# Layer 2's causal attention by pairs of batches in three units, on a Trainium2 core

## The edit

Layer 2 gets an attention of its own. It works on two batches at a time. The late queries (64 to 127) of both batches share the 128 partitions, 64 each, against all 128 keys: two units of 8 heads. The early queries (0 to 63) of both batches share the partitions against the first 64 keys only: one unit of 16 heads, each 64 wide. So a pair of batches has three units of 128x1024 where it had four. Each half-height score product is a matmul of its own, with 64 columns of the array. The probs-times-V products are 64 columns wide; those of the early unit take V from a copy (VE), in which the first 64 keys stand in both halves of the partitions, made by eight DMAs. The context of a pair is copied in one piece of 128x512. Every unit's transposes are evacuated in two halves, with a count for each bank. The sums of the Gram-Schmidt chain go to bank 7 in layer 2. The blocks of VP are ordered anew. Layer 1's attention computes as before. The diff, cut to its core:

```diff
...
+        VE = within(bias_flat, 4096, B, HU, 32)
...
-    c[:, C_CAUS:C_CAUS + 128] = np.where(np.tril(np.ones((n, n), bool)), 0.0, NEG)
+    causal = np.where(np.tril(np.ones((n, n), bool)), 0.0, NEG)
+    c[:, C_CAUS:C_CAUS + 128] = np.concatenate([causal[HS:], causal[HS:]])
+    c[:, C_EARLY:C_EARLY + HS] = np.concatenate([causal[:HS, :HS], causal[:HS, :HS]])
...
+            for g in range(NG):
+                sp.wait_ge(km_landed[g], 2 * HQ * 16)
+            sp.wait_ge(p_vm, 2 * NG)
+            for g in range(NG):
+                sp.wait_ge(p_v, NG + g + 1)
+                grp = slice(GB * g, GB * g + GB)
+                for h2 in range(2):
+                    sp.dma_start(VE[64 * h2:64 * h2 + 64, grp, :, :].rearrange("k b h e -> k b (h e)"),
+                                 VP[0:64, grp, HU * h2:HU * h2 + HU, :].rearrange("k b h e -> k b (h e)")).then_inc(ve_landed[g], 16)
...
-                pool.memset(vp6[:, :, h2, h2, DH:DH + 1], 1.0).then_inc(mask_set, 1)
+                pool.memset(VP[:, :, HU * h2:HU * h2 + HU, 16 * h2 + DH:16 * h2 + DH + 1], 1.0).then_inc(mask_set, 1)
...
-            def slot(l, b):
-                shift(NU * l + 2 * b, 2 * b % 4)
-                shift(NU * l + 2 * b + 1, (2 * b + 1) % 4)
-                gs_turn(GS * l + b)
-
             for b in range(B):
-                slot(0, b)
+                shift(2 * b, 2 * b % 4)
+                shift(2 * b + 1, (2 * b + 1) % 4)
+                gs_turn(b)
+
+            def shift_pair(p, j):
+
+                c = (3 * p + j) % 4
+                pool.wait_ge(c_add, 8 * p + (2, 4, 8)[j])
+                n = H if j == 2 else HU
+                probs = SE[:, c, :, :].rearrange("p a k -> p (a k)").rearrange("p (h k) -> p h k", h=n)
+                pool.tensor_tensor(probs, probs, MX[:, c, 0:n, None].to_broadcast([128, n, HU * S // n]), ALU.subtract).then_inc(c_sub, 1)
...
-            for b in range(B):
-                slot(1, b)
-                if b == 0:
+            for p in range(NP):
+                shift_pair(p, 0)
+                shift_pair(p, 1)
+                gs_turn(GS + 2 * p)
+                shift_pair(p, 2)
+                gs_turn(GS + 2 * p + 1)
+                if p == 0:
...
+                dots = P[:, 6 + k // GS, 256:256 + 2 * R].rearrange("p (m c) -> p m c", m=2)[:, :, 0:R - k]
...
+            def causal_attention():
+
+                def late_scores(p):
+
+                    if p % 2 == 0:
+                        pe.wait_ge(p_qf, NG + p // 2 + 1)
+                        pe.wait_ge(km_landed[p // 2], 2 * HQ * 16)
+                    pe.wait_ge(*((c_add, 8 * p) if p else (a_add, 2 * NU)))
+                    for k in range(4):
+                        rows = slice(32 * k, 32 * k + 32)
+                        for x in range(2):
+                            mm(P[HS * x:HS * x + HS, k, :], QF[rows, 2 * p + x, HS:S], KM[rows, 2 * p + x, :, :].rearrange("p j t -> p (j t)"),
+                               start=True, stop=True, skip_group_check=True).then_inc(c_qk, 1)
+
+                def early_scores(p):
+
+                    pe.wait_ge(c_add, 8 * p + 4)
+                    for k in range(4):
+                        rows = slice(32 * k, 32 * k + 32)
+                        for x in range(2):
+                            mm(P[HS * x:HS * x + HS, k, 0:HQ * HS], QF[rows, 2 * p + x, 0:HS], KM[rows, 2 * p + x, :, 0:HS],
+                               start=True, stop=True, skip_group_check=True).then_inc(c_qk, 1)
+
+                def transposes(v):
+                    if v == 0:
+                        pe.wait_ge(p_v, NG + 3)
+                    pe.wait_ge(c_exp, v + 1)
+                    for half in range(2):
+                        if v:
+                            pe.wait_ge(c_pT, 2 * v - 1 + half)
+                        for j in range(HQ):
+                            ins = tr(P[:, 4 + half, S * j:S * j + S], SE[:, v % 4, HQ * half + j, :], ident)
+                        ins.then_inc(c_T, 1)
+
+                def pv(v):
+
+                    p, j = v // 3, v % 3
+                    pe.wait_ge(c_pT, 2 * v + 2)
+                    if j == 0:
+                        if p:
+                            pe.wait_ge(c_cs, p)
+                        else:
+                            pe.wait_ge(p_v, 2 * NG)
+                    for x in range(2):
+                        b = 2 * p + x
+                        if j == 2:
+                            if v % 6 == 2 and x == 0:
+                                pe.wait_ge(ve_landed[p // 2], 2 * 16)
+                            for i in range(HU):
+                                at = 2 * S * x + S * (i // 4)
+                                ins = mm(P[32 * (i % 4):32 * (i % 4) + 32, 6, at:at + HS], VE[:, b, i, :],
+                                         pT[:, v % 2, i, HS * x:HS * x + HS], start=True, stop=True, skip_group_check=True)
+                        else:
+                            at = 2 * S * x + S * j + HS
+                            for h2 in range(2):
+                                for r in range(4):
+                                    ins = mm(P[32 * r:32 * r + 32, 6, at:at + HS], VP[:, b, HU * h2 + 4 * j + r, :],
+                                             pT[:, v % 2, 2 * r + h2, HS * x:HS * x + HS],
+                                             start=(h2 == 0), stop=(h2 == 1), skip_group_check=True)
+                    ins.then_inc(c_pv, 1)
+
+                def back(b):
+
+                    pe.wait_ge(c_cs, b // 2 + 1)
+                    pe.wait_ge(a_ctx, B + b)
+                    pe.wait_ge(gs_mask, min(2 * GS, GS + b + 4))
+                    for m in range(2):
+                        ins = tr(P[:, 7, S * m:S * m + S], cs[:, b % 2, S * m:S * m + S], ident)
+                    ins.then_inc(a_ct, 1)
+
+                for p in range(NP):
+                    late_scores(p)
+                    if p == 0:
+                        gs_dots(GS)
+                        values(1, 1)
+                        values(1, 2)
+                        early_scores(0)
+                        transposes(0)
+                        values(1, 3)
+                        gs_dots(GS + 1)
+                        continue
+                    transposes(3 * p - 2)
+                    if p >= 2:
+                        back(2 * p - 4)
+                    pv(3 * p - 3)
+                    gs_dots(GS + 2 * p)
+                    transposes(3 * p - 1)
+                    pv(3 * p - 2)
+                    early_scores(p)
+                    pv(3 * p - 1)
+                    transposes(3 * p)
+                    if p >= 2:
+                        back(2 * p - 3)
+                    gs_dots(GS + 2 * p + 1)
+
+                pe.wait_ge(c_add, 8 * NP)
+                turn_context(1, 0)
+                turn_context(1, 1)
+                transposes(NV - 2)
+                pv(NV - 3)
+                back(B - 4)
+                out_projection(1, 0)
+                transposes(NV - 1)
+                pv(NV - 2)
+                out_projection(1, 1)
+                back(B - 3)
+                turn_context(1, 2)
+                pv(NV - 1)
+                out_projection(1, 2)
+                back(B - 2)
                 back(B - 1)
...
-                    dst = VP[:, GB * g:GB * g + GB, :, :].rearrange("p b (r h2) (w e) -> p b r h2 w e", h2=2, w=2)[:, :, :, h2, h2, 0:DH]
-                    src = P[:, (7, 4, 5, 7)[g], :].rearrange("p (b r h2 e) -> p b r h2 e", b=GB, h2=2, e=DH)[:, :, :, h2, :]
+                    dst = VP[:, GB * g:GB * g + GB, HU * h2:HU * h2 + HU, 16 * h2:16 * h2 + DH]
+                    src = P[:, (7 - l, 4, 5, 7 - l)[g], :].rearrange("p (b r h2 e) -> p b r h2 e", b=GB, h2=2, e=DH)[:, :, :, h2, :]
...
+            def causal_attention():
+
+                def exps(v):
+                    act.wait_ge(c_sub, v + 1)
+                    af(SE[:, v % 4, :, :], SE[:, v % 4, :, :], ACT.Exp).then_inc(c_exp, 1)
+
+                def evac(v):
+                    if v >= 2:
+                        act.wait_ge(c_pv, v - 1)
+                    for half in range(2):
+                        act.wait_ge(c_T, 2 * v + half + 1)
+                        af(pT[:, v % 2, HQ * half:HQ * half + HQ, :].rearrange("p h k -> p (h k)"), P[:, 4 + half, :], ACT.Copy).then_inc(c_pT, 1)
+
+                values(1, 1)
+                values(1, 2)
+                exps(0)
+                gs_norm_of(GS)
+                evac(0)
+                values(1, 3)
+                exps(1)
+                for p in range(1, NP):
+                    gs_norm_of(GS + 2 * p - 1)
+                    exps(3 * p - 1)
+                    evac(3 * p - 2)
+                    gs_norm_of(GS + 2 * p)
+                    evac(3 * p - 1)
+                    exps(3 * p)
+                    exps(3 * p + 1)
+                    evac(3 * p)
+
+                out_projection(1, 0)
+                out_projection(1, 1)
```

(131 more changed lines are left out.)

204 lines of the change are left out of this document (85 added, 119 removed).

## The program it belongs to

```python
# x: [16, 128, 128], 16 heads of 8
h = layernorm(x, gamma1, beta1)
Q = (h @ Wq + bq).reshape(B, T, 16, 8).transpose(0, 2, 1, 3)   # K, V likewise
scores = jnp.einsum('bhqd,bhkd->bhqk', Q, K) / np.sqrt(8)
causal = jnp.tril(jnp.ones((T, T), dtype=bool))
scores = jnp.where(causal, scores, -jnp.inf)
attn = jax.nn.softmax(scores, axis=-1)
ctx = jnp.einsum('bhqk,bhkd->bhqd', attn, V)
x1 = x + ctx.reshape(B, T, C) @ Wo + bo
...
def gram_schmidt(X):            # of U and of V, 32 columns
    for i in range(r):
        q = Q[:, i] / (norm(Q[:, i]) + EPS)
        coeffs = q @ Q[:, i + 1:]
        Q = Q.at[:, i + 1:].add(-jnp.outer(q, coeffs))
```

## The kernel as it stood

| | |
|---|---|
| time, median of 3 runs | 333.19 us (332.38 to 334.11) |
| the profiled execution | 331.82 us, its span 330.0 us |
| PE matmuls busy | 298.5 us (90%) |
| ACT busy | 244.0 us (74%) |
| DVE busy | 235.1 us (71%) |
| POOL busy | 189.0 us (57%) |
| chain that ended last, by engine | PE 45%, POOL 22%, DVE 19%, ACT 6%, issue 5%, DMA 2% |
| exp of one unit on ACT (line 1018) | 1055 ns, 64 times |
| evacuation of one unit's transposes on ACT, whole (line 1030) | 1008 ns, 32 times |
| evacuation by halves (line 1027) | 594 ns a record, 64 times |

### One profiled run, no edit

The page is one execution under the profiler, slowest core; times in us unless marked ns, Lnnn a source line. Parts: engine busy times, 40 slices in busy tenths (PEclk is TensorE's granted clock), DMA queues, the critical chain, the costliest instruction groups (busy, mean ns, idle before and its releaser), DMA issues.

```text
span 330.0 us, 8893 instructions
## 1 busy us (share of the span) xinstructions
PE 298.5 (90%) x2985; PEld 208.0 (63%) x2985; DVE 235.1 (71%) x1484; ACT 244.0 (74%) x501; POOL 189.0 (57%) x236
## 2 busy tenths in 40 slices
PE   3998897799999999979999967999999999799995
PEld 2785455566566666847786554656666668476784
DVE  6585865878787787764286656988988867666265
ACT  6838748798999998965454467999999989654722
POOL 7870038888898989133120097989889880641000
PEclk9999999999999999999999979999999999999999
DMA  6999429999999800000000300000000000000012
GB/s 190 258 225 230 115 79 239 229 232 211 233 226 214 204 2 3 2 0 0 2 0 25 89 17 2 3 1 3 3 2 3 1 2 3 0 2 0 0 47 84
DMA packets 45037, 26.25 MB, mean 80 GB/s; under 512 B 2368, under 2 KB 43840, under 8 KB 44992
## 3 DMA queue, kind: packets, MB, share of 16 engines
q1 hardware_dynamic: 44704, 25.35, 35.6%
q10 hardware_dynamic: 288, 0.33, 0.3%
HBM read 20.95 MB, written 1.05 MB: 67 GB/s over the span
## 4 chain that ended last, share of the span: by engine, by line
PE 45%; POOL 22%; DVE 19%; ACT 6%; issue 5%; DMA 2%; SPq 0%; DVEq 0%; POOLq 0%; ACTq 0%
POOL WORK L386 16%; DVE WORK L1341 8%; PE P L763 8%; PE P L746 8%; PE P L603 6%; PE P L624 6%; PE P L649 3%; PE P L529 2%; DMA WORK<-in_x 2%; PE P L613 2%; DVE ST L1159 2%; PE P L710 1%; PE P L634 1%; DVE WORK L1229 1%; DVE V L1461 1%
## 5 line engine op out<-in xcount | busy, mean ns | idle before, releaser
L386 POOL TENSOR_TENSOR WORK<-WORK,MX 128x1024 f32<-128x1024 f32 x64 | 120.1, 1897 | 48.8 <-DVE MX L1341 48.3
L624 PEld LDWEIGHTS P<-CST,WORK 128*128 128x128 f32 x512 | 57.0, 142 | 25.7 <-issue 22.7
L624 PE MATMUL P<-CST,WORK 128*128 128x128 f32 x512 | 68.6, 277 | 3.9 <-ACT WORK L1018 2.7
L1341 DVE CUSTOM_DVE_ANT_0 WORK<-P,FS 128x128 f32<-128x128 f32 x256 | 56.5, 286 | 18.2 <-PE P L603 18.2
L1018 ACT ACTIVATE WORK<-WORK 128x1024 f32<-128x1024 f32 x64 | 67.5, 1055 | 1.1 <-POOL WORK L386 1.0
L1341 DVE CUSTOM_DVE_ANT_0 WORK<-P,CST 128x128 f32<-128x128 f32 x256 | 56.5, 286 | 14.0 <-PE P L603 14.0
L649 PE MATMUL P<-WORK,VP 128*32 128x128 f32 x1024 | 41.2, 279 | 2.8 <-DVE gcm L1324 2.8
L1341 DVE DVE_READ_ACCUMULATOR2_ANT MX<- 128x1 f32 x512 | 42.6, 83 | 0.0
L603 PE MATMUL P<-KM,QF 32*128 32x512 f32 x256 | 36.5, 640 | 1.6 <-DVE MX L1341 1.5
L1027 ACT ACTIVATE WORK<-P 128x512 f32<-128x512 f32 x64 | 34.7, 594 | 2.5 <-PE P L624 1.7
L1030 ACT ACTIVATE WORK<-P 128x1024 f32<-128x1024 f32 x32 | 32.3, 1008 | 3.2 <-PE P L624 3.2
(11 more groups left out here) (179 smaller groups left out, 541.3 us busy)
## 6 DMA issues: line engine op xcount, KB each, us to landing
FS<-in_fside_Bx16xSxS SPq DMA_DIRECT2D x64, 256.0 KB, 6.4
WORK<-in_x SPq DMA_DIRECT2D x4, 256.0 KB, 3.5
KM<-WORK SPq DMA_DIRECT2D x16, 64.0 KB, 1.9
WF<-in_w_ff SPq DMA_DIRECT2D x2, 512.0 KB, 7.1
KM<-FS SPq DMA_DIRECT2D x16, 64.0 KB, 1.9
out<-WORK SPq DMA_DIRECT2D x3, 256.0 KB, 2.3
WA<-in_w_attn SPq DMA_DIRECT2D x1, 512.0 KB, 5.9
V<-MSK SPq DMA_DIRECT2D x2, 256.0 KB, 6.7
```

The costliest lines, as they stand in the source:

```text
L386: pool.tensor_tensor(SE[:, c, :, :], SE[:, c, :, :], MX[:, c, :, None].to_broadcast([128, HU, S]), ALU.subtract).then_inc(a_sub, 1)
L624: ins = tr(P[:, 4 + half, S * j:S * j + S], SE[:, v % 4, HQ * half + j, :], ident)
L1341: ins = v.tensor_tensor_reduce(SE[:, c, hh, :], ps[:, j, :], bias, 1.0, -3.0e38, ALU.add, ALU.max, accum_out=MX[:, c, hh:hh + 1])
```

## Expected

A loop of about 8.6 us, not a busy engine, was to bound layer 2's pairs, taken as 8.9 us. Seven pairs save 7 x 1.1 = 8 us: 333.2 - 8 = 325 us, range 320 to 331.5.

## Measured

The edit saved 3.5% of the run time.

The changed kernel took 321.83 us, the median of 4 runs (320.03 to 322.77), against 333.21 us before: ratio 0.9652, 95% interval 0.9615 to 0.9689, 11.4 us less. The profiled execution has a span of 319.0 us, 11.0 less than before.

The account below looks back on a forecast made before the run.

Parts of the forecast that it names:

- No single engine bounds the stretch before: Layer 2's attention before the change: in 40 us PE is busy 35.9, ACT 36.4, POOL 34.7 and DVE 34.7 us.
- The removed work: Per pair in layer 2: POOL loses 1.90 us, ACT 1.06 plus about 0.9, PE 1.05, DVE about 1.1.
- The new score tiles overlap, PE needs about 8 us a pair: Layer 2's half-width score products expected to overlap as layer 1's 32x32 tiles do, PE needing about 8 us a pair.
- The way to slower: Score halves run one after the other, short V products cost like long ones: PE about 11 us a pair, 341 us; slower 0.07.
- A loop ends last, 8.6 us long: Layer 2, from the early rows' subtraction through to DVE's 16 short reductions, with semaphores: about 8.6 us a pair.
- 8.9 us a pair: Forecast period in layer 2, taken because the loop and ACT's list are both near 8.6 us; before, 10.0 us.
- The first pair and the tail bring about nothing: Only the seven pairs after the first save, 1.1 us each; the first pair and the tail save about nothing.

## Review

### Why the prediction was right, and where it was off

The prediction was 325 us with a range of 320 to 331.5; the kernel took 321.8. The way and the range held, the gain was under-sized: 8 us forecast, 11.4 measured.

**The main cause of the gain.** Three units instead of four take work off all four engines in every pair of batches. Before, three limits of nearly the same length stood behind each other in a pair, so relief of one engine ran into the next. This was shown on the kernel before, in its old arrangement, by leaving work out step by step. Half of every second subtraction taken from GpSimd (POOL) alone brought pairs of batches from 10.05 to 9.77 us apart and the time to 0.9949 of the kernel before; there ScalarE (ACT) was the limit, busy for 38.3 of 39.2 us with exps, evacuations and norms back to back. Half of those units' exps, transposes and evacuations taken away as well brought 9.74 us in the pairs, and 0.9899 in the time, because a third limit stood there: VectorE's (DVE's) 16 reductions of a batch and the 1.26 us until the next batch's scores, which go to the same four banks, could be read, 4.9 us a batch. Only with the reductions of every second unit halved too did the pair fall to 9.20 us and the time to 324.6 us, 0.9755 (0.9706 to 0.9803), 8.2 of the 11.4 us. TensorE's (PE's) relief was not tried apart from ACT's; PE was busy for 9.6 us of a pair before, so by its busy time it too had to be relieved to get to 9.20. The rest of the way, to 8.71 us a pair and 321.8 us, was not taken apart. The change also rearranges the work: the two half-height score products overlap, V products of half the width cost half, and the chain of waits (the pieces of work of which each releases the next) holds one whole subtraction in a pair, 1.90 us, where before it held two, 3.75 us. Which of these brings the rest is not shown.

**Point by point.**

- *No single engine bounds the stretch before.* It held. What was missed is that one of the limits had nothing to do with POOL and ACT: the forecast spoke of the engines' busy time for the kernel before and never asked how long reductions and scores alone take in turn. DVE is busy for 8.8 us of a pair, but it also waits for scores twice a pair, and together they were 9.7.
- *The removed work.* The terms held: the subtraction 1.90 us, the exp 1.06, a short reduction 0.15 us measured against an estimate of 0.15 and 0.22 for a long one.
- *The new score tiles overlap, PE needs about 8 us a pair.* The overlap held: the 16 records of a pair's late scores on 32x64 tiles ran for 1.11 us, the 8 of one batch on 32x128 tiles for 1.14. The Trainium skill, "TensorEngine Tiling (Array Packing)", section "Tiling Modes", lists 32x64 as eight tiles and says that tiles run weight loads and matmuls in parallel. By that rule, the trace agrees. The 8 us held too, at 7.9, but in part by luck. The forecast took 1.05 us of transposes off 9.0, a mean over a stretch with idle time in it; in four full pairs PE was busy for 9.6. What made up for it was not counted: scores of 1.8 us a pair instead of 2.3, and V products of 64 columns at 0.020 us a record against 0.040, 1.9 us a pair instead of 2.6. The way to slower rested on the opposite and so did not come about; by its own terms, scores 3.4 and V products 3.9 on top of that 9.0, it adds up to 10.4 us a pair and not to the 11 that it gave.
- *A loop ends last, 8.6 us long: early unit's subtraction, exp, evacuation, transposes, V products, early scores, short reductions.* The size was right and the name was half right. In the changed kernel the chain of waits runs through the Gram-Schmidt step instead (products on POOL, column sums on PE, their copy on DVE), 8.7 to 8.8 us a turn. With three of the four POOL products of that step left out in layer 2, the forecast loop did come to the top, at 8.57 us. The two are 0.14 us apart, so either name forecasts the same time. Moving DVE's copy of the step's sums behind the reductions made the pair 0.56 us longer, as ACT's norms wait for that copy and stand ahead of its evacuations.
- *8.9 us a pair.* It was 8.71. The 0.3 us on top of the loop, put there because ACT's list was taken for a limit of 8.6 us, was not needed: ACT was busy for 7.8. And the spacing before was put at 10.0, where it was 10.05 late in the stage and 10.14 over pairs 2 to 7. So a pair saved more than the 1.1 us of the forecast: pairs 2 to 7 start 50.70 us apart before and 43.63 after, 7.1 us for five periods.
- *The first pair and the tail bring about nothing.* This is the term that was mis-sized most, on both sides. The first pair alone fell from 12.99 to 9.24 us. The first two together fell from 23.15 to 19.02, 4.1 us for two periods that the forecast counted as little more than one. The kernel before lets its third batch's scores stand behind transposes and V products that have to wait; the changed one issues them first. With the second pair's scores put back behind them the changed kernel took 323.6 us, 1.8 more, and 0.7 us more for its first two pairs in the traces. But the granted clock stood at 0.50 for a part of the changed kernel's first pair and at 1.00 with the scores put back, so that 0.7 is the least, and two executions of the same code differ by 0.5 us there. How the 4.1 us divide between order and relief stays open. The last pair took 1.1 us less from its scores to its last reduction. Then the tail gave back 1.9 us: the contexts of the last two batches come as one, PE was left with a gap (0.69 of 2 us busy from 266 us on), and its granted clock stood at 0.50, which is 1.2 of 2.4 GHz, from 268 to 274 us. With the gap filled by transposes that nobody reads, the clock stayed at 1.00 and that part took 61.2 instead of 62.5 us. The Trainium skill, "TensorE: Matmul & The Clock Gate", section "What's actually happening", says that activity is what keeps the clock up and that without it the clock falls back to half. By that rule, the trace agrees. The change is not alone in it: with POOL alone relieved in the old arrangement the clock fell in the tail as well, and the tail took 62.1 us instead of 60.6.

In sum, by the traces: 7.1 us in pairs 2 to 7, 4.1 in the first two, 1.1 in the last, 0.6 ahead of layer 2, less 1.9 in the tail, 11.0 us of span.

**The evacuation in two halves.** The chain of waits holds only the first half of an evacuation, 0.59 us, before the transposes go on (as in the kernel with the shortened Gram-Schmidt step). What whole evacuations would cost here was not tried.

### What to carry to other kernels

When four engines are within a microsecond of the period, write down every loop in turn, the short ones first. Here ACT's own list was 9.8 us long and the plain exchange of scores and reductions over the same banks 9.7, both hidden under a loop of 10.05, and relief of POOL, and then of ACT and PE too, ran straight into them. A change that cuts a unit of work from all stages gets past all such loops at once. Count the first periods and the tail for themselves. Before two traces are compared there, look at the granted clock in the same stretch of both, and behind every gap that the change opens on PE.

### What the runs showed that was not expected

The products of one row group that go to different column halves, with different data moving through the same rows, overlapped fully: 16 records in 1.11 us on 32x64 tiles, 8 in 1.14 us on 32x128 tiles.

The same gap on PE does not always drop the clock. The gap of 58 to 60 us, in layer 1, stands in all these kernels. In the kernel before:

```profile
58.00:60.00 2.00, 0.69 (x13) 0.48 (x15) 2.00 (x22) 0.27 (x2) 1.23 (x1) 1.00 1.21 231
```

and in the kernel with POOL, ACT and the transposes relieved, whose program up to there is the same, with a second fall further on:

```profile
58.00:60.00 2.00, 0.70 (x10) 0.49 (x12) 2.00 (x22) 0.28 (x2) 1.24 (x1) 0.94 1.22 228
60.00:62.00 2.00, 2.00 (x36) 1.09 (x33) 0.92 (x7) 1.94 (x6) 2.00 (x2) 0.50 1.22 223
...
146.00:148.00 2.00, 2.00 (x8) 1.30 (x6) 0.00 (x0) 0.69 (x1) 0.43 (x1) 0.50 0.00 0
```

With both falls this execution reached layer 2's first scores at 188.4 us instead of 185.9, 2.5 us later. About half of that is from each: it was 1.3 us late at the last reduction of layer 1, and two other kernels, whose clock fell only the second time, reached layer 2 at 186.8 and 187.0 us. So one such fall is worth 0.9 to 1.3 us with no change of the program, which is as much as several of the differences that this study is about.
